# Graph sums: one gather per tile of edges into a ring of 128 slots, and x loaded a second time

### What does this kernel compute?

```python
def gcn_conv(x, src, dst, ew, W, b):
    deg = jax.ops.segment_sum(ew, dst, num_segments=N)
    dis = jnp.where(deg > 0, jax.lax.rsqrt(jnp.maximum(deg, 1e-12)), 0.0)
    norm = dis[src] * ew * dis[dst]
    h = x @ W
    out = jax.ops.segment_sum(norm[:, None] * h[src], dst, num_segments=N)
    return out + b
h = jax.nn.relu(gcn_conv(x, src, dst, ew, W1, b1))   # 64 columns, x is layer-normed
z = jax.nn.relu(gcn_conv(h, src, dst, ew, W2, b2))   # 32 columns
x_hat = jax.nn.sigmoid(jax.nn.relu(z @ Wd1 + bd1) @ Wd2 + bd2)
x = x + x_hat
x = x + L0_ffn(layernorm(x)); x = x + L1_gnn(layernorm(x), src, dst); x = x + L1_ffn(layernorm(x))
```

### Which lines change?

Each tile is gathered once per sum, 1,664 gathers, into slot (tile mod 128). The schedule keeps the transposed sources per tile (`srct`), packs the four slots of a quad into a word (`spack`), and a second word (`landed`) says how many tiles must have landed for the quad. TensorE loads both words and addresses the slots by register. SyncE waits for the tiles one after the other, on 64 semaphores in turn, and counts them in `arrived`, on which TensorE and the index copies of ScalarE wait. The buffers of the first load of `x` are given up before sum one, and sum two loads `x` again through SyncE's queue. Three buffers of the mixture move into the place of `acc2`.

```diff
@@ -23,9 +23,12 @@
 QUAD = 4
 WBITS = 7
 assert W <= 1 << WBITS
+SLOTS = 1 << WBITS
+LANES = 64
 SB = -(-STEPS // P)
 SP = SB * P
 assert (STEPS - 1) - (TILES - 1) < W
+assert SLOTS >= (WIN - 1) + 2 * SECT and TB * P % SLOTS == 0 and SLOTS % LANES == 0
 CH1, CH2 = 64, 32
 HEADS, HD = 8, 32
 HID = 4 * D
...
@@ -193,9 +196,11 @@
         et_ready, et_stored = ph.sem("et_ready"), ph.sem("et_stored")
         cmp_done, row_done, col_done = ph.sem("cmp_done"), ph.sem("row_done"), ph.sem("col_done")
         tile_ready, gathered = ph.sem("tile_ready"), ph.sem("gathered")
-        rel_ready, tp_done, tp_free, key_ready, place_ready, stored = (
-            ph.sem(x) for x in ("rel_ready", "tp_done", "tp_free", "key_ready", "place_ready", "stored"))
+        rel_ready, tp_done, tp_free, key_ready, place_ready, stored, src_turned, src_kept = (
+            ph.sem(x) for x in ("rel_ready", "tp_done", "tp_free", "key_ready", "place_ready", "stored", "src_turned",
+                                "src_kept"))
         block = ph.block()
+        thirds = [range(b, min(b + 3, TB)) for b in range(0, TB, 3)]
         full = (TB - 1) * P * P
         rest = (E - full) // P
         last = E - full - rest * P
@@ -271,6 +276,16 @@
             for i in range(1, QUAD):
                 own.then(dve.tensor_scalar(shifted[0:1, :], quads[:, :, i], WBITS * i, None, ALU.logical_shift_left))
                 own.then(dve.tensor_tensor(K.wpack[0:1, :], K.wpack[0:1, :], shifted[0:1, :], ALU.bitwise_or))
+            for c in range(4):
+                own.did(dve.tensor_copy(trow[0:1, c * CH:(c + 1) * CH], rowp[0:1, c, 0:CH]))
+            own.wait()
+            steps4 = trow[0:1, :].rearrange("a (q i) -> a q i", i=QUAD)
+            own.did(dve.tensor_scalar(K.landed[0:1, :], steps4[:, :, QUAD - 1], float(LANES + 1), None, ALU.add))
+            own.then(dve.tensor_scalar(K.spack[0:1, :], steps4[:, :, 0], SLOTS - 1, None, ALU.bitwise_and))
+            for i in range(1, QUAD):
+                own.then(dve.tensor_scalar(shifted[0:1, :], steps4[:, :, i], SLOTS - 1, WBITS * i, ALU.bitwise_and,
+                                           ALU.logical_shift_left))
+                own.then(dve.tensor_tensor(K.spack[0:1, :], K.spack[0:1, :], shifted[0:1, :], ALU.bitwise_or))
 
             dve.wait_ge(gathered, 16 * SB)
             own.then(dve.tensor_scalar(key[:, :, :], se[:, :, P:2 * P], 1.0, None, ALU.add))
@@ -285,6 +300,13 @@
 
         @block.tensor
         def _(pe):
+            pe.wait_ge(et_ready, 1)
+            for k, bs in enumerate(thirds):
+                if k >= 3:
+                    pe.wait_ge(src_kept, k - 2)
+                for a, b in enumerate(bs):
+                    last_mm = nc.tensor.transpose(tp[k % 3][:, a * P:(a + 1) * P], et[:, b, 0:P], K.ident[:, :])
+                last_mm.then_inc(src_turned, 1)
             pe.wait_ge(cmp_done, TB)
             for i in range(SB):
                 for b in range(TB):
@@ -297,6 +319,7 @@
                                                start=(b == 0), stop=(b == TB - 1))
             last_mm.then_inc(row_done, 1)
             pe.wait_ge(rel_ready, 1)
+            pe.wait_ge(src_kept, len(thirds))
             for i in range(SB):
                 if i >= 3:
                     pe.wait_ge(tp_free, i - 2)
@@ -307,6 +330,10 @@
 
         @block.scalar
         def _(act):
+            for k, bs in enumerate(thirds):
+                act.wait_ge(src_turned, k + 1)
+                act.activation(K.srct[:, bs[0] * P:(bs[-1] + 1) * P], tp[k % 3][:, 0:len(bs) * P], ACT.Copy
+                               ).then_inc(src_kept, 1)
             for i in range(SB):
                 act.wait_ge(tp_done, i + 1)
                 src_t = tp[i % 3][:, :].rearrange("p (a s) -> p a s", a=3)
@@ -576,26 +603,6 @@
             sp.wait_ge(stored, 16)
 
 
-def take_indices(nc, K, act, idx, slots_used, idx_ready, column):
-
-    with act.Fori(0, BLOCKS) as b:
-        for j in range(UNROLL // SECT):
-            act.wait_ge(slots_used, b * UNROLL + (j + 1) * SECT)
-            act.activation(idx[:, j * SECT:(j + 1) * SECT], column(b, j), ACT.Copy).then_inc(idx_ready, 1)
-
-
-def gather_rows(pool, table, idx, dest, idx_ready, taken, gathered):
-
-    with pool.Fori(0, BLOCKS) as b:
-        for j in range(UNROLL // SECT):
-            pool.wait_ge(idx_ready, b * (UNROLL // SECT) + j + 1)
-            pool.sem_inc(taken, 1)
-            for k in range(j * SECT, (j + 1) * SECT):
-                pool.indirect_dma_start(out=dest(k), out_offset=None, in_=table,
-                                        in_offset=bass.IndirectOffsetOnAxis(ap=idx[:, k:k + 1], axis=0)
-                                        ).then_inc(gathered[k], 16)
-
-
 def unpack(nc, word):
 
     return [nc.s_assert_within((word >> (WBITS * i)) & ((1 << WBITS) - 1), 0, W - 1,
...
@@ -608,28 +615,72 @@
     return unpack(eng.bass, eng.value_load(K.wpack[0:1, ds(quad, 1)]))
 
 
-def graph_sum(nc, K, name, table, acc, C):
+def quad_slots(pe, K, quad):
+
+    word = pe.value_load(K.spack[0:1, ds(quad, 1)], min_val=0, max_val=(1 << WBITS * QUAD) - 1)
+    slots = [pe.bass.s_assert_within((word >> (WBITS * i)) & (SLOTS - 1), 0, SLOTS - 1,
+                                     skip_runtime_bounds_check_because="seven bits of the word")
+             for i in range(QUAD)]
+    return slots, pe.value_load(K.landed[0:1, ds(quad, 1)], min_val=LANES + 1, max_val=LANES + TB * P)
+
+
+def graph_sum(nc, K, name, table, acc, C, x=None):
 
     RING = 4
+    TURNS = TB * P // SLOTS
+    LAG = SLOTS - (WIN - 1) - SECT
+    PIECE = 16
+    pieces = [(w, min(PIECE, N // P - w)) for w in range(0, N // P, PIECE)]
+    tail = N - N // P * P
     with Phase(nc, name) as ph:
-        idx = ph.sb("idx", [P, UNROLL], I32)
-        rows = ph.sb("rows", [P, UNROLL, C])
+        idx = ph.sb("idx", [P, SLOTS], I32)
+        rows = ph.sb("rows", [P, SLOTS, C])
         sel = ph.sb("sel", [P, RING * QUAD, P])
         pm = [ph.ps(f"pm{i}", [P, QUAD, C]) for i in range(RING)]
-        gathered = [ph.sem(f"gathered{k}") for k in range(UNROLL)]
-
-        idx_ready, taken, sel_ready, mm_done, added = (
-            ph.sem(x) for x in ("idx_ready", "taken", "sel_ready", "mm_done", "added"))
+        gathered = [ph.sem(f"gathered{k}") for k in range(LANES)]
+
+        idx_ready, taken, sel_ready, mm_done, added, arrived, zeroed, x_loaded = (
+            ph.sem(x_) for x_ in ("idx_ready", "taken", "sel_ready", "mm_done", "added", "arrived", "zeroed", "x_loaded"))
         block = ph.block()
 
         @block.scalar
         def _(act):
-            take_indices(nc, K, act, idx, mm_done, idx_ready,
-                         lambda b, j: K.edges[:, 0, ds(b * UNROLL + j * SECT, SECT)])
+            with act.Fori(0, TURNS) as b:
+                for j in range(SLOTS // SECT):
+                    t = b * SLOTS + j * SECT
+                    act.wait_ge(mm_done, t + (UNROLL - LAG + 1))
+                    act.wait_ge(arrived, t + SECT)
+                    act.activation(idx[:, j * SECT:(j + 1) * SECT], K.srct[:, ds(t, SECT)], ACT.Copy
+                                   ).then_inc(idx_ready, 1)
 
         @block.gpsimd
         def _(pool):
-            gather_rows(pool, table, idx, lambda k: rows[:, k, :], idx_ready, taken, gathered)
+            if x is not None:
+                pool.memset(K.x[:, N // P:W, :], 0.0).then_inc(zeroed, 1)
+            with pool.Fori(0, TURNS) as b:
+                for j in range(SLOTS // SECT):
+                    pool.wait_ge(idx_ready, b * (SLOTS // SECT) + j + 1)
+                    pool.sem_inc(taken, 1)
+                    for k in range(j * SECT, (j + 1) * SECT):
+                        pool.indirect_dma_start(out=rows[:, k, :], out_offset=None, in_=table,
+                                                in_offset=bass.IndirectOffsetOnAxis(ap=idx[:, k:k + 1], axis=0)
+                                                ).then_inc(gathered[k % LANES], 16)
+
+        @block.sync
+        def _(sp):
+            if x is not None:
+                sp.wait_ge(zeroed, 1)
+                for w, n in pieces:
+                    sp.dma_start(K.x[:, w:w + n, :], x[w * P:(w + n) * P, :].rearrange("(w p) c -> p w c", p=P)
+                                 ).then_inc(x_loaded, 16)
+                sp.dma_start(K.x[0:tail, N // P, :], x[N // P * P:N, :]).then_inc(x_loaded, 16)
+            sp.sem_inc(arrived, LANES)
+            with sp.Fori(0, TURNS) as b:
+                for k in range(SLOTS):
+                    sp.wait_ge(gathered[k % LANES], b * (16 * SLOTS // LANES) + 16 * (k // LANES + 1))
+                    sp.sem_inc(arrived, 1)
+            if x is not None:
+                sp.wait_ge(x_loaded, 16 * (len(pieces) + 1))
 
         @block.vector
         def _(dve):
@@ -660,13 +711,13 @@
             pe.sem_inc(mm_done, UNROLL)
             with pe.Fori(0, BLOCKS) as b:
                 for q in range(UNROLL // QUAD):
-
```

(30 more changed lines are left out.)

### What did one profiled run look like?

One profiled execution on the slowest core, in us unless ns is written; L12 is line 12 of the kernel. 1 busy time (PEld: TensorE's weight loads), 2 busy tenths in 40 slices (PEclk: granted clock), 3 DMA queues, 4 the chain that ended last, 5 costly groups with the idle time before them and its releaser, 6 DMA issues. The chain is left out here.

```text
span 9503.4 us, 117250 instructions
## 1 busy us (share of the span) xinstructions
PE 5713.7 (60%) x21510; PEld 4030.7 (42%) x21511; DVE 4981.1 (52%) x16019; ACT 1565.9 (16%) x3149; POOL 5185.4 (55%) x5454
## 2 busy tenths in 40 slices
PE   4755555555555444444444799966666666665069
PEld 3553334343344333333333455544444444443046
DVE  6843344343443333333333422248888888888831
ACT  0020000000001000000000333242222222222711
POOL 0007777777773777777777000027777777775041
PEclk6555555555555555555555599987777777777579
DMA  2011111111111000011010000034444444443420
GB/s 45 6 55 32 26 26 26 26 26 26 26 26 18 13 13 13 13 13 13 13 13 13 8 18 18 18 103 129 130 129 129 129 130 130 130 130 106 148 79 20
DMA packets 374024, 514.93 MB, mean 54 GB/s; under 512 B 151192, under 2 KB 269564, under 8 KB 373754
## 3 DMA queue, kind: packets, MB, share of 16 engines
q0 software_dynamic: 205072, 353.98, 16.0%
q1 hardware_dynamic: 168682, 157.71, 5.4%
HBM read 442.60 MB, written 68.72 MB: 54 GB/s over the span
## 5 line engine op out<-in xcount | busy, mean ns | idle before, releaser
L594 POOL DMA_INDIRECT conv_rows<-table,conv_idx x3520 | 3344.7, 950 | 1854.7 <-issue 1072.1
L668 PE MATMUL conv_pm<-conv_rows,conv_sel 128*128 128x64 f32 (+1 forms) x7040 | 2283.5, 423 | 2175.3 <-DMA conv_rows<-table,conv_idx 2175.0
L668 PEld LDWEIGHTS conv_pm<-conv_rows,conv_sel 128*128 128x128 f32 x7040 | 1762.9, 311 | 2696.0 <-DMA conv_rows<-table,conv_idx 1383.8
L1445 POOL DMA_INDIRECT att_rows<-ft_rows,att_idx x1760 | 1683.7, 957 | 1782.8 <-ACT att_idx L1459 1264.8
L656 DVE TENSOR_TENSOR acc<-acc,conv_pm 128x64 f32 (+1 forms) x3520 | 719.6, 204 | 2303.0 <-PE conv_pm L668 1521.4
L1603 PE MATMUL att_pm<-att_rows,att_sel 128*128 128x264 f32 x3520 | 1275.6, 517 | 150.7 <-DVE att_sel L1664 131.6
L640 DVE TENSOR_SCALAR conv_sel<-iota,edges,edge_w 128x128 f32<-128x128 f32 x3528 | 994.8, 360 | 443.6 <-issue 412.1
L1603 PEld LDWEIGHTS att_pm<-att_rows,att_sel 128*128 128x128 f32 x3520 | 836.7, 257 | 473.6 <-issue 249.1
L1762 DVE TENSOR_TENSOR sums<-sums,att_pm 128x264 f32 x1760 | 753.1, 428 | 203.5 <-PE att_pm L1603 150.9
L584 ACT ACTIVATE conv_idx<-edges 128x8 int32 x440 | 91.4, 208 | 4303.6 <-PE conv_pm L668 4252.2
L1731 DVE TENSOR_TENSOR att_rows<-att_rows,att_pwi 128x1056 f32<-128x1056 f32 x440 | 547.4, 1244 | 32.8 <-DVE att_cc L1700 16.5
(11 more groups left out here) (336 smaller groups left out, 5869.0 us busy)
## 6 DMA issues: line engine op xcount, KB each, us to landing
conv_rows<-table,conv_idx POOLq DMA_INDIRECT x3520, 2.4
att_bc<-places SPq DMA_DIRECT2D x110, 512.0 KB, 4.0
att_rows<-ft_rows,att_idx POOLq DMA_INDIRECT x1760
ft_rows<-proj_ft SPq DMA_DIRECT2D x25, 544.0 KB, 3.0
x_normal<-elu_xr SPq DMA_DIRECT2D x25, 514.0 KB
x_spilled<-x_rows SPq DMA_DIRECT2D x25, 512.0 KB, 2.9
elu_xg<-x_spilled SPq DMA_DIRECT2D x25, 512.0 KB
x_rows<-x SPq DMA_DIRECT2D x6, 2048.0 KB, 18.9
```

The source lines that it names most:

```text
L594: pool.indirect_dma_start(out=dest(k), out_offset=None, in_=table, in_offset=bass.IndirectOffsetOnAxis(ap=idx[:, k:k + 1], axis=0)).then_i ...
L668: ins = nc.tensor.matmul(pm[q % RING][:, i, :], sel[:, (q % RING) * QUAD + i, :], rows[:, k, :], start=True, stop=True)
L1445: pool.indirect_dma_start(out=rows[:, k, :], out_offset=None, in_=K.ftd, in_offset=bass.IndirectOffsetOnAxis(ap=idx[:, k:k + 1], axis=0)). ...
```

### What were the times without the change?

| | us |
|---|---|
| median of 3 runs | 9501.96 |
| lowest and highest | 9501.22 to 9505.67 |
| the profiled execution's own time | 9505.23 |
| its span in the profile | 9503.4 |
| POOL busy (55% of the span) | 5185.4 |
| PE busy (60%) | 5713.7 |
| DVE busy (52%) | 4981.1 |
| gathers of the two sums, POOL, 3520 of 950 ns | 3344.7 |
| matmuls of the two sums, PE | 2283.5 |
| PE idle before them, mostly for gathered rows | 2175.3 |

### Faster or slower?

Faster: a run takes 2.3% less time than it did.

The changed kernel took 9287.26 us (median of 8 runs, 9282.25 to 9291.72) against 9502.16 us (median of 8, 9500.4 to 9508.37) for the kernel before: a ratio of 0.9773, 95% interval 0.9762 to 0.9783, 214.9 us less. Its profiled execution took 9287.1 us with a span of 9285.4 us, 218.0 us shorter than the span before.

The account below looks back on a forecast made before the run. The prediction took GpSimd's issue of one gather per step to pace both sums. Its terms were 9502 - 241 + 34 + 4 + 5 = 9304 us, taken as 9308 us for longer unrolled loops, between 9275 and 9375 us.

Parts of the forecast that it names:

- The gathers: Both sums on GpSimd: 1,664 gathers per sum instead of 1,760, at 1.255 us each, take 241 us off.
- TensorE keeps up: TensorE in both sums: matmuls 2.5 us plus register work about 1.3 us, near 3.8 us per quad, fit within 4.75 us.
- The strongest way to slower: TensorE overlaps nothing, register loads wait out passes: 6.2 us per quad, kernel about 10,590 us; chance of slower 0.05.
- The issue of x ahead of sum two: SyncE issues the whole second x load before the first 64 landed counts, with nothing of sum two under it: +34 us.
- The schedule: Schedule on VectorE: four casts and eight row operations overrun its slack behind the gathers, +4 us.
- Tails, memset and traffic: Around the sums: waiting for a whole quad, the memset and x traffic beside the first gathers cost perhaps 5 us.
- Longer unrolled loops: Unrolled loops of the changed kernel: their greater length raises the summed 9304 us to 9308 us.

### Why was the prediction right, and where its terms were off?

The main cause is as forecast: GpSimd's issue of gathers sets the time of both sums, and there are 192 fewer. With everything of the change kept but one gather per step again, the kernel took 9528.37 us against 9287.26 us, 241.1 us more, where 2 x 96 x 1.254 us is 240.8 us. The mechanism is shown by this; that the two agree so closely is luck in part, since the medians are good to some 10 us.

- **The gathers, -241 us forecast, -252.7 us in the trace.** The count of gathers was right. Their pace was taken over unchanged, and that is the largest miss: a gather started every 1.2506 us in sum one where it was 1.2542 us, some 12 us over both sums. All of it is in the gathers' own duration: 172 of them took over 0.965 us where 312 had. With one gather per step in the new structure the pace was 1.2501 us, so it comes with the structure. A wait for whole quads in the kernel before gave less than half of it. What in the structure brings the rest is open.
- **TensorE keeps up, 3.8 us per quad forecast, 2.95 us where quads stood ready.** The matmuls were priced from steps that come one by one (2.5 us for four); four in a row take 1.91 us. The register work was priced at 1.3 us, and a second set of it cost 1.2 us (4.18 us against 2.95 us per quad); but part of one set runs under the matmuls before it (at the end of sum one the first load started at 2801.50 us, and those matmuls ended at 2802.37 us), and 1.04 us of it shows. With that work done twice over the kernel took 9282.97 us in one run, no slower. The strongest way to slower, register loads that wait for matmuls to drain at 6.2 us per quad, isn't there.
- **The issue of x ahead of sum two, +34 us forecast, +33.8 us in the trace.** The first gather came 48.62 us after the table's store instead of 14.80 us. It is a cost of order and not of traffic: with the 64 first counts given ahead of the issue the kernel took 9262.12 us, 25.1 us less, and the gathers that ran beside the load kept their pace.
- **The schedule, +4 us forecast.** VectorE's part came 4.7 us later, but 1.0 us was left at the load of x and 0.7 us at the first table's store. The stage between, which compares the sorted keys, took less from its first VectorE operation to the next stage's (78.63 to 117.89 us before, 83.15 to 119.36 us after): the idle time of VectorE at its end was 24.05 us before and 20.90 us after. No run shows why.
- **Tails, memset and traffic, +5 us forecast, +2.1 us in the trace**, which is the wait for a whole quad at the end of each sum: the same wait put into the kernel before lengthened its tails by 1.3 and 1.0 us. The memset of 0.74 us lies in the 33.8 us above.
- **Longer unrolled loops, +4 us forecast.** Nothing of it shows: the idle time ahead of a gather stayed at 0.30 us in loops of 128 gathers.

The forecast of 9308 us was 21 us too high by the medians and 24 us by the profiled executions: 12 us of pace, 4 us of loops, about 3 us each of schedule and tails, and 2 us that the rest of the kernel took less, which no run explains. So the result lay within the range because the two large terms, gathers and load, were right; the largest single error is the pace, which the forecast took as given.

### What carries over to other kernels?

Where one engine issues a transfer per unit of work at a fixed pace, and every other engine waits for it, count the transfers and remove those that bring the same data twice; here the time followed the number, 241.1 us for 192 gathers in a run that put them back. A second load that has room beside a stage should not stand, on its queue, ahead of a count that the stage waits for: 33 us of issue held up the whole sum, and moving one instruction gave 25 us back. Register work on a waiting engine is free up to the wait: doing it twice over, 1.2 us more per quad, cost nothing here. How much room is left is told by the distance between two turns in the trace, but only by a pair in which the second waited for nothing: 3.37 us between two turns held a wait for a gather, and the turn by itself took 2.95 us.

### What did the runs show of the hardware?

A gather takes GpSimd 0.94 us, or now and then up to 1.07 us, and which ones are long isn't chance. Over both sums of the kernel before, 312 of 3520 gathers took over 0.965 us, and all 312 overlapped an operation in which VectorE was building weight matrices; so did 172 of 172 in the kernel after and 135 of 135 with one gather per step in the new structure. Of these 619 a single one met an add into the sums as well. One case in the timeline of the kernel before:

```profile
4001.40 1.12 DVE L640 TENSOR_SCALAR conv_sel<-iota,edges,edge_w 128x128 f32<-128x128 f32 x4 [0.42 <-issue]
4002.26 1.06 POOL L594 DMA_INDIRECT conv_rows<-table,conv_idx  x1 [0.30 <-issue]
4003.63 0.94 POOL L594 DMA_INDIRECT conv_rows<-table,conv_idx  x1 [0.30 <-issue]
```

The gather starts 0.86 us after VectorE's group of four and takes 0.12 us more than the next one. But 1659 of the 3520 overlapped such an operation at some point, and only 312 were long, by 0.13 us at most. The two are seen side by side in the traces; that VectorE's work is the cause is not shown, since no run took it away.

The Trainium skill, in "SBUF — State Buffer", section "Who interferes with whom", names tensor_scalar among VectorE's operations that can take the port pair it shares with GpSimd, given conditions on their operands that no run here tests. The traces agree so far as every long gather met that operation, and all but one of them no add. What is lost is small: all gathers of the two sums together spent 22 us above 0.944 us each in the kernel before, and 9 us in the kernel after.

SyncE's issue of 12.8 MB in eight instructions took 33.1 us with no gathers beside it (32.64 and 0.43 us) and 35.8 us with gathers running (35.35 and 0.42 us), and those gathers kept their 1.25 us.
